# Setting up a fused two-layer graph attention kernel: another order of loads, turns and scales, and bias vectors loaded as rows

## The chip, the cores and the metric

The kernel runs on one core of one Trainium2 chip. The metric is the device time of one execution, in microseconds (us), as the median of several runs.

## The reference

Two pre-norm graph attention layers, one after the other, on 128 graphs of 128 nodes with 384 features, with 6 heads of 64. All of it is float32; the adjacency is boolean. The biases bq, bk, bv and bf are not zero.

```python
def layer(seq_inputs, Wq, bq, Wk, bk, Wv, bv, Wf, bf, graph_mask):
    q, k, v = (heads(seq_inputs @ W + b) for W, b in ((Wq, bq), (Wk, bk), (Wv, bv)))
    scores = einsum("bhqd,bhkd->bhqk", q, k) / sqrt(64)
    bias = where(graph_mask, 0.0, -9e15)[:, None]
    probs = softmax(scores + bias)
    ctx = einsum("bhqk,bhkd->bhqd", probs, v)
    return merge(ctx) @ Wf + bf

h = maximum(layernorm(x), 0.0); x = x + layer(h, L0..., adj)
h = maximum(layernorm(x), 0.0); x = x + layer(h, L1..., adj)
```

## The kernel before

Work goes in units of four graphs of one layer: 64 units in all, and every engine runs through the same slots, with a loop for most of them. Each float32 operand of a projection is split in two float16 parts (hi and lo), and three matmuls stand for one product. h is transposed in 32x32 blocks by VectorE, and the blocks are put in order by a round trip through DRAM (one transfer out, `keep_blocks`, and four back, `bring_back`), all of them issued by SyncE in its program order, in which a later transfer waits behind the waits of an earlier one. Ahead of the slots stands the setting up: the first unit's h is made, the largest element of each weight and bias is found, a power of two is worked out from it as scale, and the weights are split by it. The q and k projections of unit 0 need all four turned graphs of h (`ht_set`), and ScalarE's order in a slot puts `h_hi` of a graph of the next unit ahead of the eviction of a q or k chunk. Before, the three bias vectors of a layer are loaded so that each of 128 partitions gets single elements.

Of the kernel before, what the change touches and what calls it, by code (L numbers as in the profile page):

```python
# [7 lines left out]
F32 = mybir.dt.float32  # L8
# [7 lines left out]
P = 128  # L16
# [5 lines left out]
def build(nc, x, adj, layers, out):  # L22
# [101 lines left out]
    with ExitStack() as ctx:  # L124
# [12 lines left out]
        w_lo = [[sb(f"w{n}_lo{l}", [P, KT, H], F16) for n in NAMES] for l in range(LAYERS)]  # L137
        qk_bias_raw = [sb(f"qk_bias_raw{l}", [P, 2, KT], F32) for l in range(LAYERS)]
        v_bias_raw = [sb(f"v_bias_raw{l}", [P, KT], F32) for l in range(LAYERS)]
        qk_bias = [sb(f"qk_bias{l}", [P, 2, KT], F32) for l in range(LAYERS)]  # L140
# [65 lines left out]
        ident_set = sem("ident_set")  # L206
        setup_chain = sem("setup_chain")
        largest_found = sem("largest_found")
        largest_turned = sem("largest_turned")
        peaks_set = sem("peaks_set")  # L210
        largest_shared = sem("largest_shared")
        scales_set = sem("scales_set")
        w_hi_set = sem("w_hi_set")
# [52 lines left out]
        def head_of(s):  # L266
            return 2 * (s % PAIRS) + s // PAIRS

        block = ctx.enter_context(nc.Block())

        @block.sync
        def _(sp):
# [21 lines left out]
            def load_biases(l):  # L294
                wts = layers[l]
                with nc.allow_non_contiguous_dma(reason="3 x 384 bias values, once a layer"):
                    for j, b in enumerate(("bq", "bk")):
                        sp.dma_start(qk_bias_raw[l][:, j, :], wts[b].rearrange("(c p) -> p c", p=P)).then_inc(b_loaded[l], 16)
                    sp.dma_start(v_bias_raw[l][:, :], wts["bv"].rearrange("(c p) -> p c", p=P)).then_inc(b_loaded[l], 16)

# [9 lines left out]
            def keep_blocks(t, i, blocked, blocks, dram, kept, back, m):  # L310
# [4 lines left out]
                             ).then_inc(kept[i], 16)  # L315

            def bring_back(t, i, dram, moved, kept, back, taken, m):

                wait_apart(sp, count, taken, unit_count(t, m, PER, i - 1))
                wait_apart(sp, count, kept[i], unit_count(t, m, 16, 16))  # L320
                for quad in range(QUADS):
                    sp.dma_start(moved[i % 2][quad * SQ:(quad + 1) * SQ, :, :],  # L322
                                 dram[i, :, :, quad, :].rearrange("a r n -> r a n")).then_inc(back[i], 16)

# [8 lines left out]
            def slot(t, m):  # L333
                for i in range(PER):
                    pu, pi = graph_at(t, i, -2)
                    hu, hi = graph_at(t, i, 9)
                    su, si = graph_at(t, i, -5)
                    if exists(pu):
                        keep_blocks(pu, pi, p_blocked, p_blocks, p_dram, p_kept, p_back, m)
                    if exists(hu):  # L340
                        keep_blocks(hu, hi, h_blocked, h_blocks, h_dram, h_kept, h_back, m)
                    if exists(su) and layer_of(su) == 1:
                        store(su, si, m)
                    if i == 0 and exists(t + 2):
                        load_adj(t + 2, m)
                    if (t, i) == (-1, 0):
                        load_weight(1, 0)
                    if (t, i) == (-1, 1):
                        load_weight(1, 1)
                    if exists(t + 4) and layer_of(t + 4) == 0:  # L350
                        load_x(t + 4, i, m)
                    if exists(pu):
                        bring_back(pu, pi, p_dram, p_moved, p_kept, p_back, ctx_summed, m)
                    if exists(hu):
                        bring_back(hu, hi, h_dram, h_moved, h_kept, h_back, ht_set, m)

# [8 lines left out]
            for i in range(2):  # L365
                bring_back(0, i, h_dram, h_moved, h_kept, h_back, ht_set, None)
            for i in range(PER):
                load_x(1, i, None)
            for i in range(2, PER):
                keep_blocks(0, i, h_blocked, h_blocks, h_dram, h_kept, h_back, None)  # L370
            load_adj(0, None)
            for i in range(2, PER):
                bring_back(0, i, h_dram, h_moved, h_kept, h_back, ht_set, None)
            for i in range(PER):
                load_x(2, i, None)
            load_biases(1)
            load_out_bias(1)
            keep_blocks(1, 0, h_blocked, h_blocks, h_dram, h_kept, h_back, None)
            load_weight(1, 3)
            bring_back(1, 0, h_dram, h_moved, h_kept, h_back, ht_set, None)  # L380
            load_weight(1, 2)
            over_slots(sp, slot)
            for i in range(PER):
# [3 lines left out]
        def _(pool):  # L387
# [64 lines left out]
            for i in range(PER):  # L452
                norm(0, i, None)
            for i in range(PER):
                h_lo(0, i, None)
            for i in range(2):
                norm(1, i, None)
            over_slots(pool, slot)

        @block.tensor  # L460
        def _(pe):
            def turn_largest(l):
                pe.wait_ge(largest_found, 5 * (l + 1))

                wait(pe, scales_set, l)
                pe.transpose(ps_out[0:6, 0:P], largest[:, :], ident[:, :]).then_inc(largest_turned, 1)

            def share_largest(l):
# [98 lines left out]
            def slot(t, m):  # L567
                for i in range(PER):
                    ou, oi = graph_at(t, i, -4)
                    if exists(t + 1):  # L570
                        project_v(t + 1, i, m)
# [16 lines left out]

            pe.wait_ge(ident_set, 1)
            turn_largest(0)  # L590
            share_largest(0)
# [4 lines left out]
        def _(act):  # L596
            def weights_hi(l, j):
                act.wait_ge(scales_set, l + 1)
                nc.scalar.activation(w_hi[l][j][:, :, :], w_raw[l][j][:, :, :], ACT.Copy,
# [84 lines left out]
            for i in range(PER):  # L684
                relu(0, i, None)
            for i in range(2):
                h_hi(0, i, None)
            weights_hi(0, CAST_ORDER[0])
            weights_hi(0, CAST_ORDER[1])
            h_hi(0, 2, None)  # L690
            weights_hi(0, CAST_ORDER[2])
            h_hi(0, 3, None)
            weights_hi(0, CAST_ORDER[3])
            for i in range(2):
                relu(1, i, None)
            over_slots(act, slot)

        @block.vector
        def _(dve):
# [3 lines left out]
            def then(instruction):  # L703
                chained[0] += 1
                instruction.then_inc(setup_chain, 1)
                dve.wait_ge(setup_chain, chained[0])

            def spread_v_bias(l):
                dve.wait_ge(b_loaded[l], 48)

# [6 lines left out]
            def find_largest_bias(l):  # L717
                dve.wait_ge(b_loaded[l], 48)
                nc.vector.tensor_reduce(largest[:, 4:6], qk_bias_raw[l][:, :, :], AX_X, ALU.max,
                                        apply_absolute_value=True).then_inc(largest_found, 1)  # L720
# [11 lines left out]
            def find_scales(l):  # L732
# [6 lines left out]
                                             ALU.bitwise_and))  # L739
                nc.vector.tensor_tensor(both[:, :], power[:, 0:4:2], power[:, 1:4:2], ALU.mult)  # L740
                then(nc.vector.reciprocal(inverse[:, :], power[:, :]))
                nc.vector.tensor_scalar(w_scale[l][:, 0:3], inverse[:, 0:3], PROJ_TOP, None, ALU.mult)
                nc.vector.tensor_scalar(w_scale[l][:, 3:4], inverse[:, 3:4], OUT_TOP, None, ALU.mult)
                nc.vector.tensor_scalar(b_scale[:, :], inverse[:, 0:2], PROJ_TOP * HS, None, ALU.mult)
# [97 lines left out]
            def slot(t, m):  # L842
                for i in range(PER):
# [17 lines left out]
                    for cu, ci in pair_at(t, i):  # L861
                        if exists(cu):
                            ctx_lo(cu, ci, m)
                    if (t, i) == (-1, 0):
                        find_largest_bias(1)
                    if (t, i) == (-1, 1):
                        find_largest(1, 3)
                        find_largest(1, 2)
                        spread_v_bias(1)
                    if (t, i) == (-1, 2):  # L870
# [6 lines left out]
                    if (t, i) == (0, 1):  # L877
                        find_scales(1)
                    if t == 1:
                        weights_lo(1, CAST_ORDER[i])  # L880
# [5 lines left out]
            for i in range(PER):  # L886
                statistics(0, i, None)
                if i >= 2:
                    h_turn(0, i - 2, None)
            find_largest_bias(0)  # L890
            for j in CAST_ORDER:
                find_largest(0, j)
            spread_v_bias(0)
            find_peaks(0)
            find_scales(0)
            h_turn(0, 2, None)
            h_turn(0, 3, None)
            for j in CAST_ORDER:
                weights_lo(0, j)
            keep_out_bias(0)  # L900
            for i in range(3):
                statistics(1, i, None)
            h_turn(1, 0, None)
            over_slots(dve, slot)


# [18 lines left out]
```

## Time and profile before

| what | value |
|---|---|
| time before, median of 3 runs | 1952.4 us (1952.3 to 1955.0) |
| the profiled execution's own time | 1950.0 us |
| its span in the trace | 1948.0 us |
| PE busy | 1889.7 us (97%) |
| DVE busy | 1489.0 us (76%) |
| ACT busy | 1526.6 us (78%) |
| POOL busy | 1183.8 us (61%) |
| chain that ended last, PE's share | 91% |
| TensorE's mean granted clock | 0.992 |

PE is the matmul engine (TensorE), PEld its weight loads, DVE is VectorE, ACT is ScalarE, POOL is GpSimd, and SPq is the issuing of transfers by SyncE. The busy time is summed over the whole span, so it shows which engine fills the steady part, but not what the first 90 us wait for; those are read in the timeline. A row of the timeline gives the start and the length in us, the engine, the line of the kernel, the operation with what it writes and reads, and in brackets how long the engine had been idle and what released it.

### The profile page before, as it was taken

The page shows a single profiled execution, that of the slowest core. Times are in us where ns is not written, and L with a number is a line of the kernel's source. Part 1 is how long each engine was busy: PE and PEld are TensorE (multiplying, and loading weights), DVE is VectorE, ACT ScalarE, POOL GpSimd, SP SyncE. Part 2 cuts the span into 40 slices and gives each one's busy share as a digit, 9 for nine tenths or more (in the row PEclk, how much of TensorE's full clock was granted, in tenths as well). Part 3 has the DMA queues.
Part 4 walks back from the last instruction along what each step waited for, and adds up shares of the span by engine and source line. Part 5 has one row for each costly group of instructions (what it writes and reads, how often), then busy time and mean ns, then how long its engine had stood idle before and what let it go on. Part 6 is the DMA issues. An engine that isn't in the chain of part 4 may idle for free.

```text
span 1948.0 us, 58320 instructions
## 1 busy us (share of the span) xinstructions
PE 1889.7 (97%) x15766; PEld 1069.9 (55%) x15766; DVE 1489.0 (76%) x5312; ACT 1526.6 (78%) x4553; POOL 1183.8 (61%) x1800
## 2 busy tenths in 40 slices
PE   3899999999999999999999999999999999999996
PEld 1455555555555555555555555555555555555554
DVE  5687777777777777787777777787777777777765
ACT  3688888888888787887887788887887887887874
POOL 3576666666666566666665566666666666666642
PEclk9999999999999999999999999999999999999998
DMA  6466656666666566666665665666666666655554
GB/s 184 134 184 182 197 180 197 192 197 195 199 191 184 175 200 200 201 183 194 188 197 181 194 191 182 199 199 194 196 190 185 195 198 203 189 180 176 178 165 155
DMA packets 445248, 365.36 MB, mean 188 GB/s; under 512 B 212450, under 2 KB 412132, under 8 KB 444900
## 3 DMA queue, kind: packets, MB, share of 16 engines
q1 hardware_dynamic: 444900, 361.43, 60.4%
q8 instruction: 132, 2.16, 0.5%
q14 instruction: 216, 1.77, 0.3%
HBM read 185.09 MB, written 176.16 MB: 185 GB/s over the span
## 4 chain that ended last, share of the span: by engine, by line
PE 91%; SPq 3%; DMA 2%; issue 1%; DVE 1%; ACT 1%; POOL 0%; POOLq 0%; DVEq 0%; ACTq 0%
PE ps_qk L484 14%; PE ps_qk L485 12%; PE ps_qk L486 12%; PE ps_ctx L529 9%; PE ps_scores L545 8%; PE ps_v L484 6%; PE ps_v L485 6%; PE ps_v L486 6%; PE ps_out L484 6%; PE ps_out L486 6%; PE ps_out L485 6%; SPq L322 2%; DMA h_dram<-h_blocks 1%; ACT probs L646 1%; DMA wf_raw<-in_L_gnn_Wf 0%
## 5 line engine op out<-in xcount | busy, mean ns | idle before, releaser
L646 ACT ACTIVATE probs<-probs,exp_bias,exp_scale 128x128 f32<-128x128 f32 x1536 | 735.7, 482 | 35.2 <-POOL exp_bias L415 26.9
L420 POOL TENSOR_TENSOR probs<-probs,row_rcp 128x768 f32<-128x768 f32 x256 | 376.2, 1469 | 272.9 <-DVE row_rcp L806 272.9
L816 DVE SCALAR_TENSOR_TENSOR qk_lo<-ps_qk,qk_bias,qk_hi 128x512 f16<-128x512 f32 x384 | 288.0, 751 | 250.7 <-ACT qk_hi L630 249.6
L829 DVE CUSTOM_DVE_ANT_0 probs<-ps_scores,mask 128x128 f32<-128x128 f32 x1536 | 345.7, 287 | 97.2 <-PE ps_scores L545 69.7
L427 POOL TENSOR_TENSOR ht_lo<-h_moved,ht_hi 128x384 f16<-128x384 f32 x256 | 234.6, 916 | 287.8 <-ACT ht_hi L616 287.8
L630 ACT ACTIVATE qk_hi<-ps_qk,qk_bias 128x512 f16<-128x512 f32 x384 | 263.7, 687 | 101.0 <-PE ps_qk L486 83.8
L625 ACT ACTIVATE v<-ps_v 128x384 f32<-128x384 f32 x256 | 122.9, 480 | 223.4 <-PE ps_ctx L529 222.2
L646 ACT ACTIVATION_READ_ACCUMULATOR probs<-probs,exp_bias,exp_scale 128x1 f32 x1536 | 289.8, 189 | 0.0
L409 POOL TENSOR_TENSOR x_tile<-x_tile,out_bias 128x384 f32<-128x384 f32 x256 | 256.0, 1000 | 0.0
L484 PE MATMUL ps_v<-wv_hi,ht_hi 128*128 128x384 f16 x768 | 250.7, 326 | 4.4 <-issue 2.5
L782 DVE STREAM_TRANSPOSE p_blocks<-probs 128x768 f32<-128x768 f32 x256 | 248.1, 969 | 7.6 <-issue 5.6
L485 PE MATMUL ps_v<-wv_lo,ht_hi 128*128 128x384 f16 x768 | 250.6, 326 | 0.0
L486 PE MATMUL ps_v<-wv_hi,ht_lo 128*128 128x384 f16 x768 | 250.5, 326 | 0.0
L484 PE MATMUL ps_out<-wf_hi,ct_hi 128*128 128x384 f16 x744 | 242.5, 326 | 0.0
L485 PE MATMUL ps_out<-wf_lo,ct_hi 128*128 128x384 f16 x744 | 242.5, 326 | 0.0
L486 PE MATMUL ps_out<-wf_hi,ct_lo 128*128 128x384 f16 x744 | 242.5, 326 | 0.0
L484 PE MATMUL ps_qk<-ht_hi,wq_hi 128*128 128x512 f16 x576 | 221.2, 384 | 11.6 <-POOL ht_lo L427 6.9
L484 PE MATMUL ps_qk<-ht_hi,wk_hi 128*128 128x512 f16 x576 | 220.8, 383 | 3.4 <-DVE qk_lo L816 3.4
L485 PE MATMUL ps_qk<-ht_lo,wq_hi 128*128 128x512 f16 x576 | 220.1, 382 | 0.0
L486 PE MATMUL ps_qk<-ht_hi,wq_lo 128*128 128x512 f16 x576 | 219.8, 382 | 0.0
L485 PE MATMUL ps_qk<-ht_lo,wk_hi 128*128 128x512 f16 x576 | 219.7, 381 | 0.0
L486 PE MATMUL ps_qk<-ht_hi,wk_lo 128*128 128x512 f16 x576 | 219.6, 381 | 0.0
(99 smaller groups left out, 3484.9 us busy)
## 6 DMA issues: line engine op xcount, KB each, us to landing
p_dram<-p_blocks SPq DMA_DIRECT2D x256, 384.0 KB, 2.4
p_moved<-p_dram SPq DMA_DIRECT2D x1024, 96.0 KB, 2.4
h_dram<-h_blocks SPq DMA_DIRECT2D x256, 192.0 KB, 2.3
h_moved<-h_dram SPq DMA_DIRECT2D x1024, 48.0 KB, 1.9
x_tile<-in_x SPq DMA_DIRECT2D x128, 192.0 KB, 2.8
out_x<-x_tile SPq DMA_DIRECT2D x128, 192.0 KB, 2.5
adj_u<-in_adj SPq DMA_DIRECT2D x64, 64.0 KB, 2.4
wv_raw<-in_L_gnn_Wv SPq DMA_DIRECT2D x2, 576.0 KB, 5.0
```

The source lines that it names most:

```text
L409: nc.gpsimd.tensor_tensor(xs, xs, out_bias[l][:, :], ALU.add).then_inc(res_ready, 1)
L420: nc.gpsimd.tensor_tensor(probs[i % 2][:, :, :], probs[i % 2][:, :, :], row_rcp[i % 2][:, :].rearrange("p (a o) -> p a o", o=1) .to_broadc ...
L427: nc.gpsimd.tensor_tensor(in_order(ht_lo[b][:, :, rows]), moved_in_order(h_moved[i % 2]), in_order(ht_hi[b][:, :, rows]), ALU.subtract).th ...
L484: pe.matmul(acc, a_hi, b_hi, start=first, stop=False)
L485: pe.matmul(acc, a_hi, b_lo, start=False, stop=False)
L486: return pe.matmul(acc, a_lo, b_hi, start=False, stop=last)
L529: mm = pe.matmul(ps_ctx[i % 2][odd * DH:(odd + 1) * DH, c * P:(c + 1) * P], v[b][:, i, hd * DH:(hd + 1) * DH], turned[:, odd * PAIRS + c, ...
L630: nc.scalar.activation(qk_hi[b][:, chunk, :], ps_qk[chunk % QK_BANKS][:, :], ACT.Identity, bias=qk_bias[layer_of(t)][:, chunk // KT, chunk ...
L646: ins = nc.scalar.activation(probs[i % 2][:, s, :], probs[i % 2][:, s, :], ACT.Exp, bias=exp_bias[i % 2][:, s:s + 1], scale=exp_scale[laye ...
L782: return nc.vector.transpose(out.rearrange("p b (c k) -> p b c k", c=cols), view.rearrange("p (c b r) -> p b c r", c=cols, b=QUADS))
L816: nc.vector.scalar_tensor_tensor(out=qk_lo[b][:, chunk, :], in0=ps_qk[chunk % QK_BANKS][:, :], scalar=qk_bias[layer_of(t)][:, chunk // KT, ...
L829: ins = nc.vector.tensor_tensor_reduce(probs[i % 2][:, s, :], ps_scores[s // PAIRS][:, (s % PAIRS) * P:(s % PAIRS + 1) * P], mask[b][:, i, ...
```

## The change

It moves instructions of the setting up and of the first slots, and loads the biases in another way; the slots of the loop are as they were.

- A layer's three bias vectors are loaded as 9 rows of 128 elements, turned by one TensorE transpose into PSUM, and copied to SBUF by VectorE (`turn_biases`, `take_biases`).
- On VectorE, the turns of the first unit's graphs 2 and 3 come after three of the four weights' maxima, where they came after all scales; statistics of the second unit's graphs stand among the scales and the weights' lo parts; the second unit's first turn comes after one of the four lo parts.
- The weights' scales have a semaphore of their own (`w_scales_set`), and the other scales are worked out after them.
- On SyncE, the second unit's x is loaded in two halves, each ahead of transfers back of h; the transfers out of graphs 2 and 3 come earlier, and the third unit's x is loaded after the second unit's first turned graph has been brought back. ScalarE issues the transfers back of the first unit's graph 1.
- ScalarE makes h of the second unit's graph 0 ahead of the first unit's `h_hi`.

```diff
@@ sync
             def load_biases(l):
-                    for j, b in enumerate(("bq", "bk")):
-                        sp.dma_start(qk_bias_raw[l][:, j, :], wts[b].rearrange("(c p) -> p c", p=P)).then_inc(b_loaded[l], 16)
-                    sp.dma_start(v_bias_raw[l][:, :], wts["bv"].rearrange("(c p) -> p c", p=P)).then_inc(b_loaded[l], 16)
+                for j, b in enumerate(("bq", "bk", "bv")):
+                    sp.dma_start(bias_rows[l][j * KT:(j + 1) * KT, :], layers[l][b].rearrange("(c p) -> c p", p=P)
+                                 ).then_inc(b_loaded[l], 16)
...
             for i in range(2):
                 keep_blocks(0, i, h_blocked, h_blocks, h_dram, h_kept, h_back, None)
             for i in range(2):
-                bring_back(0, i, h_dram, h_moved, h_kept, h_back, ht_set, None)
-            for i in range(PER):
+                load_x(1, i, None)
+            bring_back(sp, count, 0, 0, h_dram, h_moved, h_kept, h_back, ht_set, None)
+            for i in range(2, PER):
+                keep_blocks(0, i, h_blocked, h_blocks, h_dram, h_kept, h_back, None)
+            for i in range(2, PER):
                 load_x(1, i, None)
             for i in range(2, PER):
-                keep_blocks(0, i, h_blocked, h_blocks, h_dram, h_kept, h_back, None)
+                bring_back(sp, count, 0, i, h_dram, h_moved, h_kept, h_back, ht_set, None)
             load_adj(0, None)
-            for i in range(2, PER):
-                bring_back(0, i, h_dram, h_moved, h_kept, h_back, ht_set, None)
-            for i in range(PER):
-                load_x(2, i, None)
             load_biases(1)
             load_out_bias(1)
             keep_blocks(1, 0, h_blocked, h_blocks, h_dram, h_kept, h_back, None)
             load_weight(1, 3)
-            bring_back(1, 0, h_dram, h_moved, h_kept, h_back, ht_set, None)
+            bring_back(sp, count, 1, 0, h_dram, h_moved, h_kept, h_back, ht_set, None)
             load_weight(1, 2)
+            for i in range(PER):
+                load_x(2, i, None)
             over_slots(sp, slot)
@@ gpsimd
             for i in range(PER):
                 norm(0, i, None)
+            norm(1, 0, None)
             for i in range(PER):
                 h_lo(0, i, None)
-            for i in range(2):
-                norm(1, i, None)
+            norm(1, 1, None)
@@ tensor
+            def turn_biases(l):
+                pe.wait_ge(b_loaded[l], 48)
+                wait(pe, scales_set, l)
+                pe.transpose(ps_out[:, 0:3 * KT], bias_rows[l][:, :], ident[0:3 * KT, 0:3 * KT]
+                             ).then_inc(biases_turned, 1)
...
+                    if (t, i) == (-1, 1):
+                        turn_biases(1)
...
             pe.wait_ge(ident_set, 1)
+            turn_biases(0)
             turn_largest(0)
@@ scalar
             def weights_hi(l, j):
-                act.wait_ge(scales_set, l + 1)
+                act.wait_ge(w_scales_set, l + 1)
...
             for i in range(PER):
                 relu(0, i, None)
+            bring_back(act, None, 0, 1, h_dram, h_moved, h_kept, h_back, ht_set, None)
+            relu(1, 0, None)
             for i in range(2):
                 h_hi(0, i, None)
...
-            for i in range(2):
-                relu(1, i, None)
+            relu(1, 1, None)
             over_slots(act, slot)
@@ vector
+            def take_biases(l):
+                dve.wait_ge(biases_turned, l + 1)
+                then(nc.vector.tensor_copy(bias_raw[l][:, :], ps_out[:, 0:3 * KT]))
...
+            take_biases(0)
             find_largest_bias(0)
-            for j in CAST_ORDER:
+            for j in CAST_ORDER[:3]:
                 find_largest(0, j)
+            h_turn(0, 2, None)
+            h_turn(0, 3, None)
+            find_largest(0, CAST_ORDER[3])
+            statistics(1, 0, None)
             spread_v_bias(0)
             find_peaks(0)
             find_scales(0)
-            h_turn(0, 2, None)
-            h_turn(0, 3, None)
-            for j in CAST_ORDER:
+            find_other_scales(0)
+            statistics(1, 1, None)
+            weights_lo(0, CAST_ORDER[0])
+            h_turn(1, 0, None)
+            for j in CAST_ORDER[1:]:
                 weights_lo(0, j)
             keep_out_bias(0)
-            for i in range(3):
-                statistics(1, i, None)
-            h_turn(1, 0, None)
+            statistics(1, 2, None)
             over_slots(dve, slot)
```

## Rows read from the trace of the kernel before

**Rows 1.** Timeline, from the weights' maxima to the first q projection.

```profile
13.84 1.35 DVE L724 TENSOR_REDUCE largest<-wk_raw 128x1 f32<-128x1152 f32 x1 [1.60 <-DMA wk_raw<-in_L_gnn_Wk]
...
21.31 1.03 DVE L782 STREAM_TRANSPOSE h_blocks<-h 128x384 f32<-128x384 f32 x2
...
25.53 3.64 SPq L322 DMA_DIRECT2D h_moved<-h_dram  x8
...
32.88 0.61 PE L484 MATMUL ps_qk<-ht_hi,wq_hi 128*128 128x512 f16 x1 [6.93 <-POOL ht_lo L427]
```

**Rows 2.** Timeline of TensorE, the two later stops of unit 0's projections.

```profile
46.05 0.39 PE L484 MATMUL ps_qk<-ht_hi,wq_hi 128*128 128x512 f16 x1 [4.65 <-DVE qk_lo L816]
...
60.03 0.39 PE L484 MATMUL ps_qk<-ht_hi,wk_hi 128*128 128x512 f16 x1 [3.36 <-DVE qk_lo L816]
```

**Rows 3.** Stretches: their bounds, length, PE's busy us, other engines, clock, DMA.

```profile
30.00:40.00 10.00, 6.06 (x21) 2.37 (x22) 7.05 (x12) 4.77 (x7) 5.95 (x12) 0.67 0.41 105
...
100.00:1000.00 900.00, 896.76 (x7577) 510.70 (x7576) 708.10 (x2528) 733.62 (x2191) 569.55 (x864) 1.00 0.63 192
```

More of the change, by code:

```diff
@@ L137, in build @@
         w_lo = [[sb(f"w{n}_lo{l}", [P, KT, H], F16) for n in NAMES] for l in range(LAYERS)]
-        qk_bias_raw = [sb(f"qk_bias_raw{l}", [P, 2, KT], F32) for l in range(LAYERS)]
-        v_bias_raw = [sb(f"v_bias_raw{l}", [P, KT], F32) for l in range(LAYERS)]
+        bias_rows = [sb(f"bias_rows{l}", [3 * KT, P], F32) for l in range(LAYERS)]
+        bias_raw = [sb(f"bias_raw{l}", [P, 3 * KT], F32) for l in range(LAYERS)]
+        qk_bias_raw = [bias_raw[l][:, 0:2 * KT].rearrange("p (j c) -> p j c", j=2) for l in range(LAYERS)]
+        v_bias_raw = [bias_raw[l][:, 2 * KT:3 * KT] for l in range(LAYERS)]
         qk_bias = [sb(f"qk_bias{l}", [P, 2, KT], F32) for l in range(LAYERS)]
@@ L207, in build @@
         setup_chain = sem("setup_chain")
+        biases_turned = sem("biases_turned")
         largest_found = sem("largest_found")
@@ L211, in build @@
         largest_shared = sem("largest_shared")
+        w_scales_set = sem("w_scales_set")
         scales_set = sem("scales_set")
@@ L267, in head_of, with bring_back @@
             return 2 * (s % PAIRS) + s // PAIRS
+        def bring_back(eng, count, t, i, dram, moved, kept, back, taken, m):
+            wait_apart(eng, count, taken, unit_count(t, m, PER, i - 1))
+            wait_apart(eng, count, kept[i], unit_count(t, m, 16, 16))
+            for quad in range(QUADS):
+                eng.dma_start(moved[i % 2][quad * SQ:(quad + 1) * SQ, :, :],
+                              dram[i, :, :, quad, :].rearrange("a r n -> r a n")).then_inc(back[i], 16)
         block = ctx.enter_context(nc.Block())
@@ L294, in load_biases @@
             def load_biases(l):
-                wts = layers[l]
-                with nc.allow_non_contiguous_dma(reason="3 x 384 bias values, once a layer"):
-                    for j, b in enumerate(("bq", "bk")):
-                        sp.dma_start(qk_bias_raw[l][:, j, :], wts[b].rearrange("(c p) -> p c", p=P)).then_inc(b_loaded[l], 16)
-                    sp.dma_start(v_bias_raw[l][:, :], wts["bv"].rearrange("(c p) -> p c", p=P)).then_inc(b_loaded[l], 16)
+                for j, b in enumerate(("bq", "bk", "bv")):
+                    sp.dma_start(bias_rows[l][j * KT:(j + 1) * KT, :], layers[l][b].rearrange("(c p) -> c p", p=P)
+                                 ).then_inc(b_loaded[l], 16)
             def load_weight(l, j):
@@ L315, in keep_blocks @@
                              ).then_inc(kept[i], 16)
[L317 to L323, printed above, removed]
             def store(t, i, m):
@@ L352, in slot @@
                     if exists(pu):
-                        bring_back(pu, pi, p_dram, p_moved, p_kept, p_back, ctx_summed, m)
+                        bring_back(sp, count, pu, pi, p_dram, p_moved, p_kept, p_back, ctx_summed, m)
                     if exists(hu):
-                        bring_back(hu, hi, h_dram, h_moved, h_kept, h_back, ht_set, m)
+                        bring_back(sp, count, hu, hi, h_dram, h_moved, h_kept, h_back, ht_set, m)
             for i in range(PER):
@@ L685, in _ @@
                 relu(0, i, None)
+            bring_back(act, None, 0, 1, h_dram, h_moved, h_kept, h_back, ht_set, None)
+            relu(1, 0, None)
             for i in range(2):
                 h_hi(0, i, None)
-            weights_hi(0, CAST_ORDER[0])
-            weights_hi(0, CAST_ORDER[1])
+            for j in CAST_ORDER[:2]:
+                weights_hi(0, j)
             h_hi(0, 2, None)
@@ L706, in then @@
                 dve.wait_ge(setup_chain, chained[0])
+            def take_biases(l):
+                dve.wait_ge(biases_turned, l + 1)
+                then(nc.vector.tensor_copy(bias_raw[l][:, :], ps_out[:, 0:3 * KT]))
             def spread_v_bias(l):
-                dve.wait_ge(b_loaded[l], 48)
                 wait(dve, out_bias_summed, l)
@@ L717, in find_largest_bias @@
             def find_largest_bias(l):
-                dve.wait_ge(b_loaded[l], 48)
-                nc.vector.tensor_reduce(largest[:, 4:6], qk_bias_raw[l][:, :, :], AX_X, ALU.max,
+                nc.vector.tensor_reduce(largest[:, 4:6], qk_bias_raw[l], AX_X, ALU.max,
                                         apply_absolute_value=True).then_inc(largest_found, 1)
@@ L739, in find_scales, with find_other_scales @@
                                              ALU.bitwise_and))
-                nc.vector.tensor_tensor(both[:, :], power[:, 0:4:2], power[:, 1:4:2], ALU.mult)
                 then(nc.vector.reciprocal(inverse[:, :], power[:, :]))
                 nc.vector.tensor_scalar(w_scale[l][:, 0:3], inverse[:, 0:3], PROJ_TOP, None, ALU.mult)
-                nc.vector.tensor_scalar(w_scale[l][:, 3:4], inverse[:, 3:4], OUT_TOP, None, ALU.mult)
+                nc.vector.tensor_scalar(w_scale[l][:, 3:4], inverse[:, 3:4], OUT_TOP, None, ALU.mult
+                                        ).then_inc(w_scales_set, 1)
+            def find_other_scales(l):
+                then(nc.vector.tensor_tensor(both[:, :], power[:, 0:4:2], power[:, 1:4:2], ALU.mult))
                 nc.vector.tensor_scalar(b_scale[:, :], inverse[:, 0:2], PROJ_TOP * HS, None, ALU.mult)
@@ L863, in slot @@
                             ctx_lo(cu, ci, m)
-                    if (t, i) == (-1, 0):
-                        find_largest_bias(1)
                     if (t, i) == (-1, 1):
@@ L868, in slot @@
                         find_largest(1, 2)
+                        take_biases(1)
+                        find_largest_bias(1)
                         spread_v_bias(1)
@@ L878, in slot @@
                         find_scales(1)
+                        find_other_scales(1)
                     if t == 1:
```

## The prediction

> From 100 us on TensorE sets the time: it is busy 896.76 of 900 us [rows 3]. So whatever brings the start of the steady part forward should come off the end, one for one, and only idle or slow TensorE time in the first 90 us can be won.
>
> The first q projection starts at 32.88 us after 6.93 us of idling, released by the last ht_lo [rows 1]. That chain starts with the turns of graphs 2 and 3, which stand behind all scales at 21.31 us, and goes on through the transfers back, issued from 25.53 us. With the change the turns follow wk's maximum, which ends at 15.19 us; they could run 6 us earlier. I count only 4 to 5 us of this: SyncE must first issue graph 0's transfers back, x loads share the DMA engines, and the scales come about 1.4 us later, behind the inserted turns and statistics. The first q projection should then start near 28.5 us.
>
> Two later stops, 4.65 and 3.36 us [rows 2], are evictions held behind h_hi of the second unit, that is, behind its round trips. Its statistics, first turn and transfers move up some 8 us, more than the projections do, so most of the first stop should vanish. The second stays in part, as the third unit's x and two weights now crowd into these round trips. I take 4 us from both. The clock, 0.67 in the stretch with most idling [rows 3], may give back a little.
>
> Sum: 4.5 + 4 = 8.5 us, 1952.4 to about 1944.
>
> It would end slower if the moved x loads stretched the second unit's round trips so that both stops grew by more than the 4.5 us won ahead of them: with 3.5 us more at each, 1952.4 - 4.5 + 7 = 1955 us.
>
> I predict 1944 us, with 1938 to 1949.5 as the range; faster by over 0.2% has a chance of 0.80, within 0.2% 0.14, slower 0.06.

## The result, and the profile after

The change made the kernel faster by 0.3%: a median of 1947.9 us (1943.25 to 1954.81, 16 runs) against 1954.53 us for the kernel before in the same comparison (1948.91 to 1959.16, 16 runs). The ratio is 0.997, with a 95% interval of 0.9958 to 0.9981; of 1954.53 us that is 5.9 us, between 3.7 and 8.2.

| what | before | after |
|---|---|---|
| span of the profiled execution | 1948.0 us | 1941.3 us |
| first q projection starts | 32.88 us | 27.73 us |
| first scores of unit 0 start | 65.33 us | 54.76 us |
| first apply of probabilities starts | 86.86 us | 76.93 us |
| TensorE busy between 20 and 90 us | 51.38 us | 58.72 us |
| granted clock, mean of 20 to 90 us | 0.89 | 0.95 |

The first apply serves as the mark for the end of the setting up. It is 9.93 us earlier in this pair of traces, while the whole span is 6.7 us shorter. Timeline of TensorE at that mark, before and after:

```profile
86.86 0.88 PE L529 MATMUL ps_ctx<-p_moved,v 128*64 128x128 f32 x12 [1.86 <-DMA p_moved<-p_dram]
```

```profile
76.93 0.88 PE L540 MATMUL ps_ctx<-p_moved,v 128*64 128x128 f32 x12 [2.09 <-DMA p_moved<-p_dram]
```

Timeline of the kernel after, VectorE and the issuing queues up to the first q projection; these rows answer to [rows 1]:

```profile
11.99 1.35 DVE L741 TENSOR_REDUCE largest<-wk_raw 128x1 f32<-128x1152 f32 x1 [0.16 <-DMA wk_raw<-in_L_gnn_Wk]
...
14.21 1.77 SPq L279 DMA_DIRECT2D h_moved<-h_dram  x4
14.21 1.07 DVE L802 STREAM_TRANSPOSE h_blocks<-h 128x384 f32<-128x384 f32 x2 [0.88 <-DMA h_dram<-h_blocks]
...
16.02 0.91 SPq L325 DMA_DIRECT2D h_dram<-h_blocks  x2
...
20.85 3.65 SPq L279 DMA_DIRECT2D h_moved<-h_dram  x8
...
27.73 0.39 PE L495 MATMUL ps_qk<-ht_hi,wq_hi 128*128 128x512 f16 x1 [1.23 <-POOL ht_lo L431]
```

The turns of graphs 2 and 3 run at 14.21 us instead of 21.31, and their transfers back are issued from 20.85 us instead of 25.53. TensorE's idle stretch ahead of the first q projection is 1.23 us, where it was 6.93.

Timeline of TensorE after, its later stops up to the first scores; they answer to [rows 2]:

```profile
32.31 0.32 PE L495 MATMUL ps_v<-wv_hi,ht_hi 128*128 128x384 f16 x1 [1.01 <-ACT v L639]
35.35 0.39 PE L495 MATMUL ps_qk<-ht_hi,wq_hi 128*128 128x512 f16 x1 [0.77 <-DVE qk_lo L836]
40.59 0.38 PE L495 MATMUL ps_qk<-ht_hi,wk_hi 128*128 128x512 f16 x1 [1.67 <-DVE qk_lo L836]
42.88 0.39 PE L495 MATMUL ps_qk<-ht_hi,wk_hi 128*128 128x512 f16 x1 [0.18 <-DVE qk_lo L836]
49.45 0.39 PE L495 MATMUL ps_qk<-ht_hi,wk_hi 128*128 128x512 f16 x1 [3.00 <-DVE qk_lo L836]
```

They add up to 6.63 us; before, in this one trace, it was 9.07 (4.65 and 3.36, and 1.06 at 39.14 us). The stretches of the kernel after, with the columns of [rows 3]; before, 30 to 40 us had a clock of 0.67:

```profile
30.00:40.00 10.00, 7.14 (x37) 3.21 (x34) 7.92 (x19) 4.44 (x8) 5.74 (x11) 1.00 0.91 282
40.00:50.00 10.00, 6.23 (x30) 2.80 (x31) 4.90 (x9) 5.25 (x10) 5.21 (x10) 1.00 0.64 181
50.00:60.00 10.00, 10.00 (x52) 4.55 (x50) 6.58 (x23) 3.11 (x6) 6.12 (x12) 0.83 0.41 108
...
100.00:1000.00 900.00, 895.07 (x7523) 508.15 (x7522) 702.96 (x2520) 728.67 (x2176) 568.04 (x859) 1.00 0.63 191
```

From the first q projection to the first scores it took 65.33 - 32.88 = 32.45 us before and 54.76 - 27.73 = 27.03 after, 5.42 less. Stops are 2.44 us of it. Most of the remaining 2.98 us is matmul speed: before, the q and k matmuls took about 0.63 us each in three stretches, around 34, 48 and 61 us, and 0.38 us otherwise; after, in one, around 51 us.

The chain of waits of the kernel after shows what holds those later stops. Columns: start, length, what.

```profile
26.42 1.92 DMA h_dram<-h_blocks
...
32.68 4.67 DMA h_dram<-h_blocks
...
39.27 2.13 DMA h_dram<-h_blocks
...
42.78 4.01 DMA h_moved<-h_dram
46.81 0.52 ACT ht_hi L630
...
48.04 0.58 ACT qk_hi L644
48.64 0.76 DVE qk_lo L836
49.45 0.39 PE ps_qk L495
```

It is the second unit's round trips, one graph after another. ScalarE splits each graph that comes back ahead of evicting a q or k chunk of unit 0, so a late graph of unit 1 stops TensorE in unit 0. The second unit's first transfer out leaves 11.68 us earlier than before. Timeline of SyncE's queue, before and after:

```profile
38.10 0.34 SPq L314 DMA_DIRECT2D h_dram<-h_blocks  x1
```

```profile
26.42 0.35 SPq L325 DMA_DIRECT2D h_dram<-h_blocks  x1
```

### The profile page after: what moved, and what is told of

The parts are those of the page before. It is cut to its first block, busy times and chain, and to the rows that moved or that the text cites. A ratio compares the mean times of both kernels' runs of the same rounds, so it can differ in the third digit from the quotient of the medians.

```text
span 1941.3 us, 58326 instructions
## 1 busy us (share of the span) xinstructions
PE 1888.5 (97%) x15768; PEld 1068.8 (55%) x15768; DVE 1490.1 (77%) x5314; ACT 1527.1 (79%) x4553; POOL 1188.4 (61%) x1800
## 4 chain that ended last, share of the span: by engine, by line
PE 74%; SPq 14%; DMA 5%; issue 4%; DVE 1%; ACT 1%; POOL 0%; DVEq 0%; ACTq 0%; POOLq 0%
PE ps_qk L495 11%; SPq L279 10%; PE ps_qk L497 10%; PE ps_qk L496 10%; PE ps_ctx L540 8%; PE ps_scores L556 6%; PE ps_v L495 5%; PE ps_v L496 5%; PE ps_v L497 5%; PE ps_out L495 5%; PE ps_out L497 5%; PE ps_out L496 5%; DMA p_dram<-p_blocks 3%; SPq L325 1%; DMA p_moved<-p_dram 1%
```

## The experiments

All times of marks are of one trace each. Each kernel was timed beside the kernel before, so ratios can be compared between experiments; where only one run was made, its time says nothing about a few microseconds (23 runs of the kernel before lie between 1946.82 and 1954.65 us). "Landing" below is the time at which the first transfer back of h is issued, which waits for the first transfer out, itself behind the weights.

### Only the first unit's turns moved

```diff
 # kernel before, VectorE
-            for j in CAST_ORDER:
+            for j in CAST_ORDER[:3]:
                 find_largest(0, j)
+            h_turn(0, 2, None)
+            h_turn(0, 3, None)
+            find_largest(0, CAST_ORDER[3])
...
-            h_turn(0, 2, None)
-            h_turn(0, 3, None)
```

> The kernel before with one edit: VectorE turns graphs 2 and 3 of the first unit after wk's maximum, with all the rest as before. Theory A (my prediction's: the turns behind the scales hold the first q projection): the turns run at about 15.3 us instead of 21.3, and the first q projection, at 32.88 us before, starts 4 to 5 us earlier. Theory B (SyncE's program order holds it: its queue is full with graph 0's and 1's transfers back and four x loads until 21.39 us): the transfers out of graphs 2 and 3 are issued at 21.4 us instead of 21.91, and the first q projection starts 0 to 0.8 us earlier, at 32 us or later; so the time is that of before.

One run took 1950.24 us, beside 1950.1 us of before. Timeline of this kernel, VectorE and SyncE's queue:

```profile
13.73 1.06 DVE L782 STREAM_TRANSPOSE h_blocks<-h 128x384 f32<-128x384 f32 x2 [0.90 <-DMA h_dram<-h_blocks]
...
13.72 3.66 SPq L322 DMA_DIRECT2D h_moved<-h_dram  x8
17.42 1.85 SPq L283 DMA_DIRECT2D x_tile<-in_x  x4
19.32 0.90 SPq L314 DMA_DIRECT2D h_dram<-h_blocks  x2
```

The turns were done by 14.8 us and their transfers out left at 19.32, 5.60 us after the queue began with the transfers back. SyncE issued all that time: eight transfers back and four x loads. Counted from landing, the kernel before has 6.07 us here, and 5.60 in its second trace below. So the early turns by themselves are worth 0 to 0.5 us: theory B. The first q projection at 30.68 us, 2.20 earlier than in the first trace of before, fits neither range; landing was 2.12 us earlier (13.72 against 15.84), in a part of the program that the edit doesn't touch. From landing to the first q projection it is 16.96 us here and 17.04 us in that trace.

### The biases loaded as single elements again

```diff
 # kernel after
-                    sp.dma_start(bias_rows[l][j * KT:(j + 1) * KT, :], layers[l][b].rearrange("(c p) -> c p", p=P)
+                    sp.dma_start(bias_raw[l][:, j * KT:(j + 1) * KT], layers[l][b].rearrange("(c p) -> p c", p=P)
...
-            turn_biases(0)          # and turn_biases(1), and the copies out of PSUM
```

> The changed kernel with the bias vectors loaded as single elements again, without the two transposes and copies. If the element loads take DMA time ahead of the weights, wk's maximum starts about 1.5 us later than the 11.99 us of the changed kernel, and the first q projection, at 27.73 us, moves by 1 to 1.5 us; the first apply of probabilities, at 76.93 us, moves by 1 to 2 us, or 0.05 to 0.1% of the time. If the rows are worth nothing, all three stay within 0.3 us. If they were the main cause of the gain, the first apply would be 5 us or more later.

The median was 1943.54 us (10 runs) against 1950.1 us, ratio 0.9967 (0.9954 to 0.998): the whole gain is still there. wk's maximum started at 12.41 us, the first q projection at 27.95 us, the first apply at 78.62 us. The first two are within 0.5 us of the changed kernel's, the third is 1.69 later. Three other kernels below that do load rows had wk's maximum at 13.02, 13.46 and 13.70 us, so what the single elements cost, if anything, is less than executions differ by themselves. The rows were not what brought the gain.

### The third unit's x loads put back

```diff
 # kernel after, SyncE
             load_adj(0, None)
+            for i in range(PER):
+                load_x(2, i, None)
...
             load_weight(1, 2)
-            for i in range(PER):
-                load_x(2, i, None)
```

> The changed kernel with the third unit's four x loads put back ahead of the second unit's first transfer out (after the adjacency load). Theory A (the second unit's first round trip sets the first stops, so each issue of 0.43 us and each byte ahead of it counts): its transfers back are issued 2 to 4 us later than 28.40 us, the stop at 35.35 us grows from 0.77 to 2 to 4 us, and the first apply comes 1 to 3 us later than 76.93 us. Theory B (the x loads cost the same wherever they stand, as the later round trips meet them else): the stop at 35.35 us grows, but the later ones (1.67 and 3.00 us) shrink by as much, and the first apply stays within 0.7 us.

One run took 1948.46 us. Timeline of TensorE in this kernel:

```profile
38.35 0.39 PE L495 MATMUL ps_qk<-ht_hi,wq_hi 128*128 128x512 f16 x1 [2.12 <-DVE qk_lo L836]
43.59 0.38 PE L495 MATMUL ps_qk<-ht_hi,wk_hi 128*128 128x512 f16 x1 [1.66 <-DVE qk_lo L836]
50.20 0.39 PE L495 MATMUL ps_qk<-ht_hi,wk_hi 128*128 128x512 f16 x1 [1.10 <-DVE qk_lo L836]
...
76.69 0.89 PE L540 MATMUL ps_ctx<-p_moved,v 128*64 128x128 f32 x12 [2.19 <-DMA p_moved<-p_dram]
```

The first stop grew by 1.35 us and the last shrank by 1.90, and the first apply came at 76.69 us, within 0.3 us of the changed kernel's, though landing was 1.5 us later (15.72 against 14.21). That is theory B by the marks: this move is worth nothing that one trace can show.

### The second unit's work put back late

```diff
 # kernel after; VectorE, and norm (GpSimd) and relu (ScalarE) of unit 1 likewise
-            statistics(1, 0, None)
...
-            statistics(1, 1, None)
-            weights_lo(0, CAST_ORDER[0])
-            h_turn(1, 0, None)
-            for j in CAST_ORDER[1:]:
+            for j in CAST_ORDER:
                 weights_lo(0, j)
             keep_out_bias(0)
-            statistics(1, 2, None)
+            for i in range(3):
+                statistics(1, i, None)
+            h_turn(1, 0, None)
```

> The changed kernel with the second unit's work on VectorE, GpSimd and ScalarE put back in its old places (statistics, norms, relus and first turn after the first unit's), so that only the first unit's part, the biases and the loads are left of the change. Theory A (the gain has two parts: the first unit's 5.15 us up to the first q projection, and the second unit's earlier round trips, 5.4 us, as 2.4 us of stops and 3.0 us of matmuls at the lower clock): the first q projection stays at 27 to 27.8 us, the stop after it returns to 3 us or more, the granted clock of 30 to 40 us falls below 0.9, and the first apply is at 79 to 82 us; the time keeps about half of the gain, ratio to before 0.998 to 0.9985. Theory B (the first unit's earlier start carries everything, as the second unit's chain follows it): the first apply stays within 1 us of 76.93 us and the clock at 1.00.

The median was 1950.25 us (12 runs) against 1950.1, ratio 1.0001 (0.9991 to 1.0011): nothing of the gain is left. Timeline of TensorE, and of SyncE's queue at the second unit's first round trip:

```profile
28.66 0.39 PE L495 MATMUL ps_qk<-ht_hi,wq_hi 128*128 128x512 f16 x1 [0.93 <-POOL ht_lo L431]
...
34.92 0.32 PE L495 MATMUL ps_v<-wv_hi,ht_hi 128*128 128x384 f16 x1 [2.68 <-ACT v L639]
41.44 0.39 PE L495 MATMUL ps_qk<-ht_hi,wq_hi 128*128 128x512 f16 x1 [2.58 <-DVE qk_lo L836]
47.98 0.38 PE L495 MATMUL ps_qk<-ht_hi,wk_hi 128*128 128x512 f16 x1 [1.27 <-DVE qk_lo L836]
50.48 0.39 PE L495 MATMUL ps_qk<-ht_hi,wk_hi 128*128 128x512 f16 x1 [0.40 <-DVE qk_lo L836]
57.36 0.39 PE L495 MATMUL ps_qk<-ht_hi,wk_hi 128*128 128x512 f16 x1 [3.30 <-DVE qk_lo L836]
...
83.58 0.88 PE L540 MATMUL ps_ctx<-p_moved,v 128*64 128x128 f32 x12 [2.09 <-DMA p_moved<-p_dram]
```

```profile
25.36 0.25 SPq L319 DMA_DIRECT2D p_moved<-in_L_gnn_bf  x1
33.88 0.35 SPq L325 DMA_DIRECT2D h_dram<-h_blocks  x1
```

The first q projection is still early, at 28.66 us, but the stops behind it are 10.23 us (2.68, 2.58, 1.27, 0.40, 3.30) where the changed kernel has 6.63, the clock is 0.83 in both 30 to 40 and 40 to 50 us, and the first apply is 6.65 us later. SyncE is ready at 25.6 us for the second unit's first transfer out, which leaves at 33.88; in the changed kernel it leaves at 26.42. Theory B falls. Theory A is right that the second unit's part counts, but the loss is larger than it allowed: the first apply is outside its 79 to 82 us, and nothing of the gain is left where it left half.

This kernel keeps SyncE's new order, so the loads of layer 1's weights and of the third unit's x stand behind the late transfer out; those of x are issued from 38.29 us, and in the kernel before from 29.21 us. How much of the 10.23 us of stops that order adds is not shown.

### The first unit's turns put back behind the scales

```diff
 # kernel after, VectorE (and relu(1, 0) on ScalarE two weights later)
-            h_turn(0, 2, None)
-            h_turn(0, 3, None)
             find_largest(0, CAST_ORDER[3])
...
             find_other_scales(0)
+            h_turn(0, 2, None)
+            h_turn(0, 3, None)
             statistics(1, 1, None)
```

> The changed kernel with the first unit's turns of graphs 2 and 3 put back behind all scales (and ScalarE's relu of the second unit's first graph moved behind the first two weights' hi parts, as it waits for these turns); SyncE's new order and the second unit's earlier statistics and turn stay. Theory A (with SyncE's queue now free by 18 us, the turns' place is what counts; in the kernel before it was not): the transfers out of graphs 2 and 3 are issued at 23 us or later instead of 16.0, the first q projection starts at 32.5 to 34 us instead of 27.73, the second unit's transfers, issued behind them, slide too, and the first apply is at 82 us or later, ratio to before 0.998 to 1.000. Theory B (the second unit's part alone brings the gain, as the putting back of that part left nothing of it): the first apply stays below 80 us and the ratio at 0.9975 or less.

The median was 1947.58 us (10 runs) against 1949.85, ratio 0.9985 (0.9969 to 1.0001). Timeline of TensorE:

```profile
32.43 0.61 PE L495 MATMUL ps_qk<-ht_hi,wq_hi 128*128 128x512 f16 x1 [3.75 <-POOL ht_lo L431]
...
44.37 0.38 PE L495 MATMUL ps_qk<-ht_hi,wk_hi 128*128 128x512 f16 x1 [0.18 <-DVE qk_lo L836]
47.12 0.39 PE L495 MATMUL ps_qk<-ht_hi,wk_hi 128*128 128x512 f16 x1 [0.65 <-DVE qk_lo L836]
53.21 0.39 PE L495 MATMUL ps_qk<-ht_hi,wk_hi 128*128 128x512 f16 x1 [2.52 <-DVE qk_lo L836]
...
79.30 0.88 PE L540 MATMUL ps_ctx<-p_moved,v 128*64 128x128 f32 x12 [1.96 <-DMA p_moved<-p_dram]
```

The first q projection starts as late as before, at 32.43 us, yet the first apply comes at 79.30 us, only 2.37 us behind the changed kernel's: the stops ahead of unit 0's later chunks have shrunk to 3.35 us. The mark speaks for theory B. The ratio lies where theory A put it, but its interval reaches from the whole gain to none, so the time decides nothing by itself. Counted from landing, the first q projection comes at 17.00 us, as in the kernel before (17.04) and with the turns alone moved (16.96), and at 13.52 us in the changed kernel: the early turns and SyncE's new order bring 3.5 us together, and in these traces neither brings anything without the other.

### The kernel before, a second trace

> The kernel before once more, unchanged, for a second trace of it. Its wk maximum started at 13.84 us, and at 11.47 us in the kernel that differs from it only behind that point, so the landing of the weights varies between executions. If so, this trace has it anywhere from 11.4 to 14 us and the first apply at 84 to 87.5 us, and the 9.93 us by which the changed kernel's first apply came earlier hold up to 2 us of chance. If not, wk's maximum starts at 13.6 to 14.1 us and the first apply is at 86.5 to 87.2 us.

One run took 1947.89 us. wk's maximum started at 12.11 us and landing was 14.52 us (13.84 and 15.84 in the first trace). The first apply came at 82.87 us, earlier than I allowed; timeline of TensorE:

```profile
31.60 0.61 PE L484 MATMUL ps_qk<-ht_hi,wq_hi 128*128 128x512 f16 x1 [4.87 <-POOL ht_lo L427]
...
44.38 0.61 PE L484 MATMUL ps_qk<-ht_hi,wq_hi 128*128 128x512 f16 x1 [4.23 <-DVE qk_lo L816]
57.40 0.39 PE L484 MATMUL ps_qk<-ht_hi,wk_hi 128*128 128x512 f16 x1 [1.61 <-DVE qk_lo L816]
```

So one and the same kernel has its first apply at 86.86 and at 82.87 us. Of the 3.99 us, 1.32 are landing, and its q and k matmuls took 0.6 us in two stretches, not three: 19 of them up to the first scores, against 22 in the first trace and 4 in the changed kernel's.

The stops behind its first q projection are 0.84, 4.23 and 1.61 us, 6.68 in all, against 9.07 in the first trace and 6.63 in the changed kernel's. So the 2.44 us of shorter stops, read from one pair of traces, do not stand up to a second trace. From the first q projection (31.60 us) to the first scores (61.45 us) it took 29.85 us, still 2.82 more than in the changed kernel, and the stops are as long. The 15 more slow matmuls, each of which starts 0.43 us behind the last and not 0.22, account for some 3.2 us, an estimate from these rows.

Counted from landing to the first apply, which takes the chance of the weights' loads out:

| kernel | landing | first q | first scores | first apply | landing to apply | ratio of times |
|---|---|---|---|---|---|---|
| before | 15.84 | 32.88 | 65.33 | 86.86 | 71.02 | 1 |
| before, again | 14.52 | 31.60 | 61.45 | 82.87 | 68.35 | 1 |
| before, turns alone early | 13.72 | 30.68 | 62.95 | 84.48 | 70.76 | one run |
| after | 14.21 | 27.73 | 54.76 | 76.93 | 62.72 | 0.997 |
| after, biases as elements | 14.46 | 27.95 | 56.50 | 78.62 | 64.16 | 0.9967 |
| after, third x back | 15.72 | 29.38 | 54.42 | 76.69 | 60.97 | one run |
| after, second unit late | 15.03 | 28.66 | 61.41 | 83.58 | 68.55 | 1.0001 |
| after, first turns late | 15.43 | 32.43 | 57.26 | 79.30 | 63.87 | 0.9985 |

From the first apply to the end of the span it is 1861.1, 1863.2 and 1863.8 us in the first three rows and 1864.4, 1863.7, 1869.7, 1866.3 and 1865.6 us in the others. So a part of what a mark shows can be gone at the end, and with one trace of a kernel the marks say less about its time than the ratio does.

## Why the prediction came out right, and which of its steps did not

**The measured time and its main cause.** 1944 us was predicted with 1938 to 1949.5 as the range, and the kernel took 1947.9 us, with a ratio of 0.997 to the kernel before (0.9958 to 0.9981). The forecast was a gain of 8.5 us, 4.5 from an earlier first q projection and 4 from two shorter stops of TensorE; measured were 5.9 us (3.7 to 8.2). The direction and the range were right, but the two terms were not, and that they came out near the measured gain is partly luck. The main cause is that the second unit's h is made and sent on its round trips through DRAM earlier. Its first transfer out left at 26.42 us instead of 38.10, 11.7 us earlier where some 8 were forecast. With that part alone put back (the second unit's statistics, norms, relus and first turn behind the first unit's work) the kernel took 1950.25 us against 1950.1 us, ratio 1.0001 (0.9991 to 1.0011): no gain was left. So the gain needs this part. That it is enough without the first unit's part is said by the marks of one trace, and not by the time (below). In that kernel the first transfer out left at 33.88 us, though SyncE was ready from 25.6 us, and TensorE's first apply of probabilities came at 83.58 us and not at 76.93.

**That the steady part hands on, one for one, what the setting up wins.** Not contradicted, but loosely tested. From the issue of the first transfer back to the first apply the kernel before took 71.02 and 68.35 us in two traces and the changed one 62.72, so 5.6 to 8.3 us were won, and the times give 5.9 us (3.7 to 8.2). From the first apply to the end of the span it was 1861.1 and 1863.2 us before and 1864.4 us in the changed kernel, so 1.2 to 3.3 us of the marks' gain were gone at the end of these traces. Between 95 and 1900 us TensorE had further stops of 6.59 and 8.85 us in the two traces of before and 8.52 us in the changed kernel's. The two traces of one kernel differ by 2.26 us in this, so a loss there can't be told from chance.

**That the first q projection would start near 28.5 us.** Right as a time (27.73 us), but with chance in it and not by the cause that I named alone. Of the 5.15 us by which it came earlier, 1.63 are the first transfer back of h, issued at 14.21 instead of 15.84 us, and the unchanged kernel issued it at 14.52 us in another trace. Counted from that issue, the first q projection came at 13.52 us and before at 17.04 and 17.08: the 4.5 us of the sum were 3.5. I said that the turns of graphs 2 and 3, standing behind the scales, held it. Moving only the turns in the kernel before, with SyncE's order as it was, sent their blocks out 5.60 us after the first transfer back was issued; the unchanged kernel had 6.07 and 5.60 us. SyncE's queue was full with eight transfers back and four x loads until then. Counted in the same way, the first q projection came at 16.96 us with the early turns and the old order, and at 17.00 us with the new order and the late turns. The turns and SyncE's new order are needed together.

**That those 4.5 us would come off the end.** This is the step that failed. An earlier first q projection is worth little while the second unit's graphs come back late, because ScalarE's order puts each of them ahead of an eviction (a copy of a result out of PSUM) that TensorE waits for. With the second unit's part put back, the first q projection was at 28.66 us and the time still that of before: stops of 10.23 us behind it, against 6.63 in the changed kernel, had eaten it up; that kernel also issued the third unit's x behind the late transfer out, and what this adds to the stops isn't shown. The other way round, with the first unit's turns put back behind the scales, the first q projection was at 32.43 us, as late as before, and the first apply still at 79.30 us; that kernel's ratio was 0.9985 (0.9969 to 1.0001). By the marks of one trace each, counted from the first transfer back issued and against the mean of the two traces of before (69.69 us), the second unit's part with the rest but without the early turns wins 5.8 us, the first unit's part without the second 1.1 us, both together 7.0 us. The two traces of before differ by 2.67 us, so the 1.1 us is not clear of chance. How the time divides between them is open: the interval of 0.9985 includes both 0.997 and no gain at all.

**That 4 us would come from the two later stops.** Mis-sized: all stops behind the first q projection fell from 9.07 to 6.63 us, by 2.44, and in a second trace of the unchanged kernel they were 6.68 us (0.84, 4.23 and 1.61). The change took off them between nothing and 2.4 us. In the first pair of traces the stop of 4.65 us fell to 0.77, as forecast, but the later ones, 3.36 us before, are 1.67, 0.18 and 3.00. The chain of waits puts them down to round trips one behind another (transfers out of 4.67 and 2.13 us, a transfer back of 4.01). I blamed the third unit's x loads for crowding them; with these loads put back the first apply was at 76.69 us against 76.93, so they are no part of it that one trace can show.

**That the clock "may give back a little".** It gave at least as much as the stops. Of the 5.42 us that the stretch from the first q projection to the first scores became shorter, 2.98 us are not stops. Before, q and k matmuls took 0.6 instead of 0.38 us in three stretches, each beginning at or just behind a stop of 3.4 to 6.9 us; after, in one, behind the stop of 3.00 us. In the second trace of the unchanged kernel 19 such matmuls stood in two stretches, behind stops of 4.87 and 4.23 us, against 4 in the changed kernel: that stretch was 2.82 us longer than the changed kernel's with stops of the same length, so there the clock is nearly the whole difference. I had left this out of the sum, which came near only because both of its terms were too large and this one was missing. I had also called 30 to 40 us, at 0.67, the stretch with most idling. TensorE was busy 6.06 us in it, but only 5.19 us from 20 to 30 and 5.35 from 40 to 50, at clocks of 0.99 and 0.84.

**Biases as rows.** The prediction gave them no term, and none was due: with single elements again the ratio was 0.9967 (0.9954 to 0.998). The Trainium skill, "DMA: Bandwidth & Descriptors", under "Why small descriptors are slow (HBM only)", says that every descriptor carries a fixed overhead. No cost of it shows here. Up to 16 us the trace has 1554 packets under 512 bytes with single elements and 465 with rows, but the first q projection moved by only 0.22 us (27.95 against 27.73).

## What to carry to other kernels

When a pipeline is filled, take the chain of the second item (here the second unit of four graphs) as seriously as the first item's: a matmul that starts earlier only waits longer if its evictions stand, in some engine's order, behind the next item's data. Before moving an instruction ahead, look at the in-order queue that its result has to pass, here SyncE's, which issued without a pause for 5.5 us. And take the unchanged kernel's trace twice before putting a few microseconds of the setting up down to a change: here the second trace took away the whole difference in stops (6.68 against 6.63 us) and left the one in matmul speed.

## What the runs showed of the hardware

- The same program's setting up varies by 4 us between executions: first apply at 86.86 and 82.87 us. The first transfer back was issued anywhere from 13.72 to 15.84 us, in the kernel before and a copy of it that differs only behind that point.
- The places at which matmuls run slow vary as well. The unchanged kernel had three slow stretches in one trace and two in another. The Trainium skill, "TensorE: Matmul & The Clock Gate", under "What's actually happening", says that the cold phase of one and the same kernel varies between runs; these two traces agree.
- The granted clock in the record isn't always what the matmuls show. In the second trace of before the stretch from 30 to 40 us is recorded at 1.00, while q and k matmuls at 32 to 35 us took 0.63 us each, as they did in the first trace, where the same time has a clock of 0.50, the lower of the two levels (1.2 GHz). The lengths of the matmuls are the better witness.
- Short stops of TensorE for probabilities that come back late from DRAM are scattered over the steady part by chance: between 95 and 1900 us there were 2 in one trace of the kernel before and 7 in the other.
